# Moving the K projection of the next attention head into the attention loop of the current one

## The diff under test

The K projection of head h+1 is cut into its four groups, and one is emitted after each query block of head h, ahead of VectorE's copies of that block's result. The four Q groups stay at the head's start; the K groups of head 0 are emitted before the loop. K of head h+1 is written over the block of Q of head h that has just been used, so Q and K swap buffers from head to head. Squares of all groups share one buffer (`ATTS[3]`), the sum of the squares is taken one group later (`pop_sq`) instead of two, and the exponentials have three buffers instead of four. The shift has a column for each parity of the head. The weights of the next head are loaded once the last Q group is through.

```diff
-    def emit_proj_stab(h, fin_hook=None):
...
-                pending.append((j, nb, tk_s2))
-                if len(pending) > 2:
-                    pop_stab()
-                if j == 0 and nb == 1 and fin_hook is not None:
-                    fin_hook()
-        while pending:
-            pop_stab()
...
+    QB = [Q2, K2]
+    st["pend_sq"] = None
+
+    def pop_sq():
...
+        pbk = b_.pb[0][:].bitcast(F32)
+        b_.wait("t", b_.pb_free[0])
+        b_.wait("t", tk_s2)
+        tk_nm = b_.sig("t", E["t"].matmul(pbk[0:1, 0:512], A["ONESB"][:], ATTS[3],
+                                          start=True, stop=True))
+        st["sqmm"] = tk_nm
+        b_.wait("v", tk_nm)
+        if st.get(("sqfirst", hh, which)) is None:
+            st["sqfirst", hh, which] = 1
+            tk_r = b_.seq("v", E["v"].reduce_max(out=mx, in_=pbk[0:1, 0:512], axis=AX.X))
+        else:
+            tk_r = b_.seq("v", E["v"].reduce_max(out=tmp, in_=pbk[0:1, 0:512], axis=AX.X))
+            tk_r = b_.seq("v", E["v"].tensor_tensor(out=mx, in0=mx, in1=tmp, op=ALU.max))
+        b_.pb_free[0] = tk_r
+
+    def proj_group(h, which, nb):
+        OUT = QB[h % 2] if which == "q" else QB[1 - h % 2]
+        WS = A["WQS"] if which == "q" else A["WKS"]
+        nbs = slice(nb * 512, (nb + 1) * 512)
+        bank = b_.ps[5]
+        b_.wait("t", b_.ps_free[5])
+        b_.wait("t", st["dq", h] if which == "q" else st["dk", h])
+        for icx in range(IC):
+            mm = E["t"].matmul(bank[:], WS[:, icx, :], LNXT[:, icx, nbs],
+                               start=(icx == 0), stop=(icx == IC - 1))
+        tk_mm = b_.sig("t", mm)
+        if which == "q" and nb == 3:
+            st["qk_used"] = tk_mm
+        b_.wait("v", tk_mm)
+        tk_ev = b_.sig("v", E["v"].tensor_copy(out=OUT[:, nbs], in_=bank[:]))
+        b_.ps_free[5] = tk_ev
+        pop_sq()
+        b_.wait("v", st["sqmm"])
+        b_.wait("v", tk_ev)
+        tk_s2 = b_.seq("v", E["v"].tensor_tensor(out=ATTS[3], in0=OUT[:, nbs],
+                                                 in1=OUT[:, nbs], op=ALU.mult))
+        st["pend_sq"] = (h, which, tk_s2)
...
+    for nb in range(4):
+        proj_group(0, "k", nb)
     for h in range(16):
-        emit_proj_stab(h, fin_hook=pop_fin)
+        for nb in range(4):
+            proj_group(h, "q", nb)
+            if nb == 1:
+                pop_fin()
+        pop_sq()
+        stab_chain(h)
         if h + 1 < 16:
             emit_qk_dma(h + 1)
...
-                if j >= 4:
-                    b_.wait("s", tk_av[j - 4])
-                tk_e = b_.sig("s", E["s"].activation(out=ATTS[j % 4], in_=b_.ps[SCB[j % 3]][:],
+                if j >= 3:
+                    b_.wait("s", tk_av[j - 3])
+                tk_e = b_.sig("s", E["s"].activation(out=ATTS[j % 3], in_=b_.ps[SCB[j % 3]][:],
...
+            if h + 1 < 16:
+                proj_group(h + 1, "k", qq)
             b_.wait("v", tk_av[NT - 1])
             b_.wait("v", st.get("avs_done"))
             b_.seq("v", E["v"].tensor_copy(out=A["RDEN"][:], in_=av[64:65, :]))
```

More of the change, by code:

```diff
@@ L949, in emit_qk_dma @@
         st["dk", h] = b_.dma("g", A["WKS"][:, :, 64:128], wk, sem="qb")
-    def emit_proj_stab(h, fin_hook=None):
[L952 to L993, removed]
-                pending.append((j, nb, tk_s2))
-                if len(pending) > 2:
-                    pop_stab()
-                if j == 0 and nb == 1 and fin_hook is not None:
-                    fin_hook()
-        while pending:
-            pop_stab()
-        ms = A["TMPS"][0:1, 3:4]
-        tk_m = b_.seq("v", E["v"].tensor_tensor(out=ms, in0=mxq, in1=mxk, op=ALU.add))
@@ new lines, in emit_l0attn @@
+    QB = [Q2, K2]
+    st["pend_sq"] = None
+    def pop_sq():
+        if st["pend_sq"] is None:
+            return
+        hh, which, tk_s2 = st["pend_sq"]
+        st["pend_sq"] = None
+        par = hh % 2
+        mx = A["TMPS"][0:1, 8 * par + (0 if which == "q" else 1):8 * par + (1 if which == "q" else 2)]
+        tmp = A["TMPS"][0:1, 8 * par + 2:8 * par + 3]
+        pbk = b_.pb[0][:].bitcast(F32)
[12 more added lines that the diff above has]
+        b_.pb_free[0] = tk_r
@@ L1003, in emit_proj_stab, with stab_chain @@
+    def stab_chain(h):
+        par = h % 2
+        ms = A["TMPS"][0:1, 8 * par + 3:8 * par + 4]
+        tk_m = b_.seq("v", E["v"].tensor_tensor(out=ms, in0=A["TMPS"][0:1, 8 * par:8 * par + 1],
+                                                in1=A["TMPS"][0:1, 8 * par + 1:8 * par + 2],
+                                                op=ALU.add))
         tk_m = b_.seq("v", E["v"].tensor_scalar(out=ms, in0=ms, scalar1=-0.03125,
@@ L1010, in emit_proj_stab @@
         b_.waits("v", [tk_bc, st["lastexp"]])
-        st["negm"] = b_.sig("v", E["v"].tensor_copy(out=A["NEGM"][:, 0:1], in_=bank[:, 0:1]))
+        st["negm"] = b_.sig("v", E["v"].tensor_copy(out=A["NEGM"][:, par:par + 1],
+                                                    in_=bank[:, 0:1]))
         b_.pb_free[0] = st["negm"]
@@ L1056, in emit_l0attn @@
     st["acc"] = None
+    st["sqmm"] = None
+    for nb in range(4):
+        proj_group(0, "k", nb)
     for h in range(16):
-        emit_proj_stab(h, fin_hook=pop_fin)
+        for nb in range(4):
[4 more added lines that the diff above has]
+        stab_chain(h)
         if h + 1 < 16:
@@ L1068, in emit_l0attn @@
             SCB = (0, 1, 4)
+            Qb = QB[h % 2]
+            Kb = QB[1 - h % 2]
             def emit_scores(kt):
@@ L1072, in emit_scores @@
                 b_.wait("t", b_.ps_free[SCB[kt % 3]])
-                tk_sc[kt] = b_.sig("t", E["t"].matmul(sb_[:], K2[:, ts(kt)], Q2[:, qqs],
+                tk_sc[kt] = b_.sig("t", E["t"].matmul(sb_[:], Kb[:, ts(kt)], Qb[:, qqs],
                                                       start=True, stop=True))
@@ L1077, in emit_exp @@
                 b_.waits("s", [tk_sc[j], tk_negm])
-                if j >= 4:
-                    b_.wait("s", tk_av[j - 4])
-                tk_e = b_.sig("s", E["s"].activation(out=ATTS[j % 4], in_=b_.ps[SCB[j % 3]][:],
+                if j >= 3:
+                    b_.wait("s", tk_av[j - 3])
+                tk_e = b_.sig("s", E["s"].activation(out=ATTS[j % 3], in_=b_.ps[SCB[j % 3]][:],
                                                      func=AF.Exp, scale=0.0625,
-                                                     bias=A["NEGM"][:, 0:1]))
+                                                     bias=A["NEGM"][:, h % 2:h % 2 + 1]))
                 st["lastexp"] = tk_e
@@ L1098, in emit_l0attn @@
                 tk_av[kt] = b_.sig("t", E["t"].matmul(av[0:65, :], V[:, kt, 65 * h:65 * h + 65],
-                                                      ATTS[kt % 4],
+                                                      ATTS[kt % 3],
                                                       start=(kt == 0), stop=(kt == NT - 1)))
```

## What the kernel has to compute

```python
q = (x @ Wq).reshape(B, N, H, Dh)
k = (x @ Wk).reshape(B, N, H, Dh)
v = (x @ Wv).reshape(B, N, H, Dh)
scores = jnp.einsum('bqhd,bkhd->bhqk', q, k) * Dh ** (-0.5)
attn = jax.nn.softmax(scores, axis=-1)
std_out = jnp.einsum('bhqk,bkhd->bqhd', attn, v).reshape(B, N, D)
...
out = (STD_RATIO * std_out + SPLAT_RATIO * flow) @ Wo
```

## Where the time went without the edit

| | |
|---|---|
| time, median of 2 runs | 11914.66 us (11879.71 to 11949.6) |
| profiled execution: its own time | 11959.76 us |
| profiled execution: span of the slowest core | 11958.3 us |
| granted TensorE clock, cores 0 to 7 | 0.791 to 0.802 |
| PE / DVE / ACT / POOL busy, share of the span | 71% / 32% / 22% / 10% |
| exponentials, L1080 (x2048) | 1254.3 us busy |
| scores, L1073 (x2048) | 880.3 us busy |
| matmul with V, L1098 (x2048) | 877.9 us busy |
| Q and K projection, L982 (x2048) | 544.0 us busy, 146.0 us idle before it |
| reciprocal, L1016 (x128) | 428.1 us busy, 3344 ns each |

### Its profile

How to read it: one execution, slowest core, us unless ns; L and a number is a source line. 1 busy time by engine, 2 the same in 40 slices (tenths; PEclk the granted TensorE clock), 3 DMA queues, 4 the chain that set the end, 5 groups by cost and what they waited for, 6 DMA issues and landing times.

```text
span 11958.3 us, 104927 instructions; the slowest of 8 cores (11819.1 to 11958.3 us)
## 1 busy us (share of the span) xinstructions
PE 8442.8 (71%) x33181; PEld 3304.1 (28%) x33181; DVE 3787.0 (32%) x7756; ACT 2575.3 (22%) x4375; POOL 1196.5 (10%) x2063
## 2 busy tenths in 40 slices
PE   1199657777698389653887965777769838965488
PEld 1044212222243133221333421222224313321133
DVE  1133224444444310233103422444444431023310
ACT  0100304444301111321111030434430111132111
POOL 1100010000000023000230011000000002300033
PEclk6577768888898589775998976888889758976599
DMA  7600450010010023000342054001001003300034
GB/s 146 81 36 22 67 71 6 6 8 6 9 43 21 6 87 124 27 22 2 100 129 84 22 72 66 6 6 8 6 9 43 25 2 96 124 20 22 1 107 142
DMA packets 398757, 561.54 MB, mean 47 GB/s; under 512 B 214068, under 2 KB 298228, under 8 KB 391576
## 3 DMA queue, kind: packets, MB, share of 16 engines
q0 software_dynamic: 371760, 499.83, 19.5%
q1 hardware_dynamic: 26472, 55.02, 1.5%
HBM read 663.94 MB, written 54.66 MB: 60 GB/s over the span
## 4 chain that ended last, share of the span: by engine, by line
PE 55%; DVE 16%; DMA 12%; issue 9%; ACT 5%; another core or an unknown queue 2%; DVEq 1%; POOL 1%; ACTq 0%; POOLq 0%; SPq 0%; PEld 0%; PEldq 0%
PE ps L638 8%; PE ps L640 8%; PE ps L1495 7%; PE ps L982 5%; DMA LNXP<-w2hp_scr 4%; DVE DPOOL L1016 4%; DMA LNXP<-L_attn_Wt 3%; PE ps L1515 3%; PE ps L1073 3%; PE ps L1098 2%; PE ps L1592 2%; ACT SCR L525 2%; PE ps L1261 2%; PE ps L658 2%; PE ps L1276 2%
## 5 line engine op out<-in xcount | busy, mean ns | idle before, releaser
L638 PE MATMUL ps<-SCRB,LNXT 128*128 128x512 bf16 x4096 | 1614.1, 394 | 0.0
L640 PE MATMUL ps<-SCRB,LNXT 128*128 128x512 bf16 x4096 | 1613.5, 394 | 0.0
L1080 ACT ACTIVATE SCR<-ps,NEGM 128x512 bf16<-128x512 f32 x2048 | 1254.3, 699 | 1543.0 <-PE ps L1073 1500.3
L1515 PE MATMUL ps<-LNXP,SCRB 128*128 128x512 bf16 x4096 | 981.1, 383 | 153.0 <-DMA LNXP<-w2hp_scr 110.3
L1073 PE MATMUL ps<-INFL 128*128 128x512 bf16 x2048 | 880.3, 451 | 55.1 <-ACT SCR L1080 51.2
L1098 PE MATMUL ps<-SCR,LNXP 128*65 128x512 bf16 x2048 | 877.9, 436 | 44.6 <-ACT SCR L1080 43.0
L1495 PE MATMUL ps<-LNXT,LNXP 128*128 128x512 bf16 x4096 | 890.8, 379 | 8.7 <-DMA LNXP<-w1pk_scr 8.6
L525 ACT ACTIVATE SCR<-X 128x1024 bf16<-128x1024 f32 x192 | 202.8, 1056 | 2943.6 <-DVEq L97 2364.8
L1501 ACT ACTIVATE SCRB<-ps,B1HC 128x512 bf16<-128x512 f32 x512 | 351.7, 687 | 1865.0 <-PE ps L1495 1865.0
L646 DVE SCALAR_TENSOR_TENSOR X<-ps,G,X 128x512 f32<-128x512 f32 x512 | 384.5, 751 | 1150.8 <-PE ps L640 1150.8
L1526 DVE SCALAR_TENSOR_TENSOR X<-ps,MASK,X 128x512 f32<-128x512 f32 x128 | 87.2, 744 | 1981.7 <-PE ps L1523 1981.7
(11 more groups left out here) (360 smaller groups left out, 8106.2 us busy)
## 6 DMA issues: line engine op xcount, KB each, us to landing
LNXP<-w1pk_scr POOLq DMA_DIRECT2D x512, 256.0 KB, 2.9
LNXP<-w2hp_scr POOLq DMA_DIRECT2D x1024, 128.0 KB, 2.4
SCRB<-wet_scr POOLq DMA_DIRECT2D x32, 2048.0 KB, 8.4
LNXP<-L_attn_Wt POOLq DMA_DIRECT2D x128, 512.0 KB, 6.5
X<-L_attn_x SPq DMA_DIRECT2D x8, 2048.0 KB, 22.6
SCRB<-L_ffn_We POOLq DMA_DIRECT2D x32, 512.0 KB, 18.5
wet_scr<-SCRB SPq DMA_DIRECT2D x16, 1024.0 KB, 7.3
LNXP<-inwt_scr POOLq DMA_DIRECT2D x64, 256.0 KB, 2.8
```

The source lines that it names most:

```text
L638: E["t"].matmul(b_.ps[bk0][:], LNXT[:, icx, ts(t)], we[:, icx, 0:512], start=(icx == 0), stop=(icx == IC - 1))
L640: mm = E["t"].matmul(b_.ps[bk1][:], LNXT[:, icx, ts(t)], we[:, icx, 512:1024], start=(icx == 0), stop=(icx == IC - 1))
L1080: tk_e = b_.sig("s", E["s"].activation(out=ATTS[j % 4], in_=b_.ps[SCB[j % 3]][:], func=AF.Exp, scale=0.0625, bias=A["NEGM"][:, 0:1]))
L1515: mm = E["t"].matmul(bank[:], HHT[:, hc, ts(tt)], W2BF[:, sl, 0:512], start=(hc == 0), stop=False)
```

## Measured

The edit cost 1.2% of the run time.

| | before | after |
|---|---|---|
| lowest time | 11868.56 us | 12009.6 us |
| profiled execution: its own time | 11959.76 us | 11996.35 us |
| profiled execution: span of the slowest core | 11958.3 us | 11994.8 us |
| granted TensorE clock in it, cores 0 to 7 | 0.791 to 0.802 | 0.797 to 0.800 |

The change made the kernel slower: the ratio of after to before is 1.0119, 95% interval 1.0066 to 1.0172, against a forecast of 12,080 us or 1.4%.

What follows compares the result with a forecast made beforehand. Chains crossing TensorE and VectorE, not one busy engine, were taken to pace a head: 6.9 us gained, 12.4 lost, net 5.5 for some 30 heads, +165 us, giving 12,080 us; range 11,920 to 12,200 us.

Steps and rivals of the forecast that it cites:

- The net forecast: Whole head: gain in the projection phase less loss at three block ends, net loss 5.5 us a head, +165 us.
- The mechanism and the sign: Projection phase and block ends: chains crossing TensorE and VectorE pace a head; more is lost than gained, 1.4% slower.
- The gain in the projection phase: Between heads: K groups leave (10.7 us), shorter reduction queue (0.9), later reciprocal gives back 4.7; net gain 6.9 us a head.
- The loss in the chains: Three block ends a head: K group and VectorE's K work delay the sum's copy, 4.1 us each, 12.4 a head.
- The clock: TensorE: longer stalls could lower the granted clock and add to the loss; no size given.
- No cost of the new loads and the third buffer: Weight loads and exponentials in attention: the new loads and third exp buffer cost nothing.
- The way to the other side: Block ends: VectorE's K work hides behind exponentials, leaving 1.74 us per block, 5.2 against 6.9 gained; about 11,860 us.

## Looking back

### Why the prediction was right

**The main cause.** The time was lost at the block ends inside attention. There VectorE did the next head's K work (copy, reduction, square) before it copied the finished block's sum and took its reciprocal, and TensorE held the broadcast matmul of that reciprocal at a fixed place in its order. From a block's end to that matmul it took 5.7 us before and 8.8 to 9.6 us after, 10.6 us more a head. That is more than the 8.2 us a head which the shorter projection phase gave back. With only VectorE's order changed, so that the block's copies and reciprocal come before the K work, the same kernel fell from 11979 to 11617 us, below the 11873 us before.

**Direction and size.** Forecast were 12,080 us and 1.4% slower; measured was a ratio of 1.0119 (1.0066 to 1.0172), with the lowest time 12009.6 us. The net forecast was 5.5 us a head; the traces show 4.8 in the first batch and 4.1 in the second. The mechanism and the sign came out as forecast. That the sum came so close is partly luck: the gain was put 1.3 us too small and the loss in the chains 1.8 us too large, and 2.4 us a head that the sum did not hold (in the rest of the blocks and in the first block) made up for most of that.

**The gain in the projection phase** was put at 11.6 us for K groups and reductions that leave it, less 4.7 us because the reciprocal there starts later, net 6.9. Between heads of the same parity the reciprocal started 10.38 us into the phase instead of 5.99 us, 4.4 us later, and the mean phase shrank from 36.9 to 28.8 us, by 8.2. The step held and was 1.3 us too small. About half of that is the price of a group: the forecast took the 1.74 us of matmuls of the phase's first group, but the K groups took 1.90 us each and started 2.84 us apart, not 2.68.

**The loss in the chains** was put at 4.1 us at each of three blocks. It was 3.0, 3.6 and 3.9 us. The first is shorter because no reduction of earlier squares stands there: that of the last Q group is done before the loop. At 12.4 us a head against 10.6 measured, that term was 1.8 us too large.

**The clock** was named as something that could add to the loss, without a price. The stretches behind the broadcast matmul became 2.0 us a head longer, and in them TensorE spent 15.1 us at the lower clock level (1.2 GHz) instead of 11.5. With the waits before that matmul shortened from 7.8 to 3.1 us and then to nothing, by VectorE's order alone, this time fell to 8.3 and 3.4 us. The Trainium skill, in "TensorE: Matmul & The Clock Gate", section "Why this matters for your kernels", warns that idle gaps between bursts of matmuls send the clock back to its lower level; these traces agree in direction, with waits of 2.4 to 2.9 us a block after the change and 1.1 us before. Not all of the 2.0 us need be the clock's: with three buffers for the exponentials instead of four, and nothing else changed in the kernel before, these stretches grew by 0.8 us a head.

**No cost of the new loads and the third buffer** was the forecast. That held nearly: with three buffers alone the kernel before took 1.0042 (0.9986 to 1.0098) of its time, by the spans 14 us more. The wait for projection weights rose only from 5.5 to 7.2 us in a batch of core 4.

**The way to the other side**, that VectorE's K work would hide behind the exponentials, did not come about in the order in which the change was written. It did once that order was changed: with the two copies alone ahead of K the spans fell to 11757 us, with the reciprocal too to 11617 us. The estimate for it, 11,860 us, was still too high, since it left TensorE the full 1.74 us of each K group, 5.2 us a head: with the chain out of the way the wait that had stood before the broadcast matmul took up part of it, and the three chains of a head together cost only 2.5 us more than before (19.7 against 17.2). The rest of the blocks became 1.5 us shorter, and the projection phase 9.3 us shorter instead of the 6.9 us forecast.

### What to carry to other kernels

Work that is moved into a busy engine's idle time takes its helpers along: look at which engine starts the next chain at that place, and whether the moved work's copies and reductions stand ahead of it in that engine's order. Emit the start of the long chain first (here two copies and a reciprocal) and the filler behind it; the same instructions went from 0.9% slower to 2.2% faster than before that way, by the spans. A matmul held at a fixed place in the stream waits for as long as its operand comes later than the work ahead of it ends (here 7.8 us a head instead of 3.3), and the stretches behind the longer waits ran at the lower clock for longer.

### What the runs showed of the hardware

The cost of a wait on TensorE is not only its length. Cutting 4.8 us a head from the chains, by putting the two copies of the finished block ahead of the K work, went with 2.2 us less in the stretches behind them, which hold the same work: there the time at the lower clock level fell from 15.1 to 8.3 us. The granted clock over the attention loop, 0.84 before and after the change, rose to 0.87 by that, and to 0.90 with the reciprocal ahead of the K work as well. Most of the first batch's attention loop on one core, in the order before, after, copies first, reciprocal first (columns: stretch and length, busy time of PE, weight loads, DVE, ACT and POOL, clock, then share and rate of the DMA):

```profile
1690.00:3080.00 1390.00, 1027.62 (x3229) 327.39 (x3293) 661.96 (x948) 622.89 (x1016) 49.98 (x57) 0.84 0.09 7
```

```profile
1690.00:3140.00 1450.00, 1037.45 (x3188) 324.22 (x3251) 650.32 (x932) 614.76 (x1000) 49.95 (x57) 0.84 0.09 6
```

```profile
1690.00:2950.00 1260.00, 948.53 (x3048) 293.41 (x3107) 613.66 (x890) 575.56 (x948) 53.47 (x61) 0.87 0.11 8
```

```profile
1690.00:2880.00 1190.00, 926.18 (x3049) 286.14 (x3110) 617.91 (x888) 569.37 (x946) 49.97 (x57) 0.90 0.11 8
```

The reciprocal of one row of 512 values takes 3.34 us on VectorE, eight times the 0.42 us of the scaling of the same row that follows it. The Trainium skill, in "VectorE: DVE Perf Modes", section "First, the fixed hardware budget", says that the reciprocal is an iterative division with a repeat count of 8; the ratio of these two rows fits that. On a single partition it is the longest piece of the chain that decided this case.
